# Joining the attention's last sums in PSUM, and router logits from blocks that are not yet normalised

## The diff under test

TensorE joins `g` and the message in a PSUM bank by two products with the identity, and VectorE adds the bank to `X` in one operation. In the same block TensorE turns each tile of `X`, ScalarE copies it out, and TensorE multiplies it with router weights that VectorE has scaled by gamma; the products stay in bank 4. Two sums over the rows of the scaled weights are made with a product by ones. In the router block four small VectorE operations form the logits from the products, the reciprocal deviations and these sums; ScalarE makes the normalised rows that are stored to the table; the router's own transposes, copies and products are gone.

```diff
-                    def add_msg(t, b):
-                        x = c.X[:, t, :].rearrange("p (h d) -> p h d", h=GH)
-                        v.tensor_tensor(x, x, msg[:, t, :].unsqueeze(1).to_broadcast([P, GH, GD]), ALU.add).then_inc(msg_added, 1)
-
-                    def add_g(t, b):
-                        dve.wait_ge(msg_added, t + 1)
-                        dve.wait_ge(g_ready, t + 1)
-                        v.tensor_tensor(c.X[:, t, :], c.X[:, t, :], g[:, b, :], ALU.add).then_inc(added, 1)
+                    dve.sem_inc(msg_ready, 1)
+                    dve.wait_ge(by_summed, 1)
...
+                    def add(t, b):
+                        dve.wait_ge(joined, t + 1)
+                        v.tensor_tensor(c.X[:, t, :], c.X[:, t, :], banks[b][0:P, 0:D], ALU.add).then_inc(added, 1)
...
-                    over_tiles(dve, (add_msg, 2), (add_g, 1), stats)
+                    over_tiles(dve, (add, 1), stats)
...
+                    def copy_t(t, b):
+                        act.wait_ge(turned, t + 1)
+                        wait_from(act, logits, t - 1)
+                        nc.scalar.activation(xT[:, b, :, :], banks[2 + b][:, 0:256].rearrange("p (k n) -> p k n", k=2)[:, :, 0:P], ACT.Copy).then_inc(t_ready, 1)
                     act.wait_ge(rs_ready, 1)
-                    over_tiles(act, scale)
+                    over_tiles(act, (scale, 3), copy_t)
...
+                @block.tensor
+                def _(pe):
...
+                    def join(t, b):
+                        wait_from(pe, added, t - 1)
+                        pe.wait_ge(g_ready, t + 1)
+                        o = banks[b][0:P, 0:D]
+                        mm(o, c.ident[0:P, 0:P], g[:, b, :], start=True, stop=False)
+                        mm(o.rearrange("p (h d) -> p h d", h=GH), c.ident[0:P, 0:P], msg[:, t, :].unsqueeze(1).to_broadcast([P, GH, GD]), start=False, stop=True).then_inc(joined, 1)
+
+                    def turn(t, b):
+                        pe.wait_ge(added, t + 1)
+                        wait_from(pe, t_ready, t - 1)
+                        for k in range(2):
+                            last = nc.tensor.transpose(banks[2 + b][:, k * 128:k * 128 + P], c.X[:, t, k * 128:(k + 1) * 128], c.ident[0:P, 0:P])
+                        last.then_inc(turned, 1)
+
+                    def logit(t, b):
+                        pe.wait_ge(t_ready, t + 1)
+                        for k in range(2):
+                            last = mm(banks[4][0:P, EXPERTS * t:EXPERTS * t + EXPERTS], xT[:, b, k, :], experts.w_by[:, 0, k, :], start=(t == 0 and k == 0), stop=(k == 1),
+                                      skip_group_check=True)
+                        last.then_inc(logits, 1)
+                    pe.wait_ge(msg_ready, 1)
+                    for t in range(-2, WIN):
+                        for step, lead in ((join, 2), (turn, 1), (logit, 0)):
+                            if 0 <= t + lead < WIN:
+                                step(t + lead, (t + lead) % 2)
...
+                order.then(v.tensor_tensor(shift[:, :, :], c.nmr[:, :].unsqueeze(2).to_broadcast(wide), w.rows[:, 0, :].unsqueeze(1).to_broadcast(wide), ALU.mult))
+                order.then(v.tensor_tensor(shift[:, :, :], shift[:, :, :], w.rows[:, 1, :].unsqueeze(1).to_broadcast(wide), ALU.add))
+                order.then(v.tensor_tensor(logit[:, :, :], c.rstd[:, :].unsqueeze(2).to_broadcast(wide),
+                                           banks[4][0:P, 0:EXPERTS * WIN].rearrange("p (t e) -> p t e", e=EXPERTS), ALU.mult))
+                order.then(v.tensor_tensor(logit[:, :, :], logit[:, :, :], shift[:, :, :], ALU.add))
                 for t in range(WIN):
-                    c.normalised(HN[:, t, :], t).then_inc(hn_ready, 1)
...
+                    nc.scalar.activation(HN[:, t, :], c.X[:, t, :], ACT.Identity, scale=c.rstd[:, t:t + 1], bias=c.nmr[:, t:t + 1]).then_inc(hn_ready, 1)
```

More of the change, by code:

```diff
@@ L1459, in attention_preparation, with attention_stage @@
     return Programs(sync=sync, vector=vector, gpsimd=gpsimd)
-def attention_stage(c, prepared, load_experts):
+def attention_stage(c, prepared, load_experts, experts):
     nc, A, banks = c.nc, c.A, c.banks
@@ L1723, in attention_stage @@
             rs, w_n2, g = ub("rs", [P, WIN]), ub("w_n2", [P, D]), ub("g", [P, 2, D])
-            scaled = ub("scaled", [P, 2, D])
-            landed, order_s, s_ready, exped, ms_ready, rooted, scaled_ready, g_ready, msg_added, stats_made, added, var_ready, std_ready, rs_ready = c.sem(
-                *("atc_" + n for n in ("landed", "order", "s_ready", "exped", "ms", "rooted", "scaled_ready", "g_ready", "msg_added", "stats_made", "added", "var", "std", "rs_ready")))
+            scaled, xT = ub("scaled", [P, 2, D]), ub("xT", [128, 2, 2, P])
+            landed, order_s, s_ready, exped, ms_ready, rooted, scaled_ready, g_ready, msg_ready, joined, stats_made, added, var_ready, std_ready, rs_ready = c.sem(
+                *("atc_" + n for n in ("landed", "order", "s_ready", "exped", "ms", "rooted", "scaled_ready", "g_ready", "msg_ready", "joined", "stats_made", "added", "var", "std", "rs_ready")))
+            by_ready, by_summed, turned, t_ready, logits = c.sem(*("atc_" + n for n in ("by_ready", "by_summed", "turned", "t_ready", "logits")))
             with nc.Block() as block:
@@ L1743, in _ @@
                     v.scalar_tensor_tensor(out=rs[:, :], in0=s, scalar=1.0 / D, in1=a, op0=ALU.mult, op1=ALU.add).then_inc(ms_ready, 1)
+                    for k in range(2):
+                        for i in range(2):
+                            last = v.tensor_scalar(experts.w_by[:, i, k, :], experts.w_r[:, k, :], experts.affine[:, i, k:k + 1], None, ALU.mult)
+                    last.then_inc(by_ready, 1)
                     dve.wait_ge(rooted, 1)
@@ L1759, in _ @@
                             order.then(v.tensor_tensor(msg[:, :, :], msg[:, :, :], part[:, :, :], ALU.add))
-                    def add_msg(t, b):
-                        x = c.X[:, t, :].rearrange("p (h d) -> p h d", h=GH)
-                        v.tensor_tensor(x, x, msg[:, t, :].unsqueeze(1).to_broadcast([P, GH, GD]), ALU.add).then_inc(msg_added, 1)
-                    def add_g(t, b):
-                        dve.wait_ge(msg_added, t + 1)
-                        dve.wait_ge(g_ready, t + 1)
-                        v.tensor_tensor(c.X[:, t, :], c.X[:, t, :], g[:, b, :], ALU.add).then_inc(added, 1)
+                    dve.sem_inc(msg_ready, 1)
+                    dve.wait_ge(by_summed, 1)
+                    sums = banks[5][0:P, 0:2 * EXPERTS].rearrange("p (i e) -> p i e", i=2)
+                    order.then(v.tensor_copy(experts.rows[:, 0, :], sums[:, 0, :]))
+                    order.then(v.tensor_tensor(experts.rows[:, 1, :], experts.b_r[:, :], sums[:, 1, :], ALU.add))
+                    def add(t, b):
+                        dve.wait_ge(joined, t + 1)
+                        v.tensor_tensor(c.X[:, t, :], c.X[:, t, :], banks[b][0:P, 0:D], ALU.add).then_inc(added, 1)
                     def stats(t, b):
@@ L1780, in scale @@
                         pool.wait_ge(scaled_ready, t + 1)
-                        wait_from(pool, added, t - 1)
+                        wait_from(pool, joined, t - 1)
                         nc.gpsimd.tensor_tensor(g[:, b, :], scaled[:, b, :], w_n2[:, :], ALU.mult).then_inc(g_ready, 1)
@@ L1798, in _ @@
                     c.root(act, var_ready, std_ready)
+                @block.tensor
+                def _(pe):
+                    mm = nc.tensor.matmul
+                    pe.wait_ge(by_ready, 1)
+                    for i in range(2):
+                        for k in range(2):
+                            last = mm(banks[5][0:P, EXPERTS * i:EXPERTS * i + EXPERTS], c.ones[:, 0:P], experts.w_by[:, i, k, :], start=(i == 0 and k == 0), stop=(k == 1),
+                                      skip_group_check=True)
+                    last.then_inc(by_summed, 1)
+                    def join(t, b):
[7 more added lines that the diff above has]
+                        wait_from(pe, t_ready, t - 1)
+                        for k in range(2):
+                            last = nc.tensor.transpose(banks[2 + b][:, k * 128:k * 128 + P], c.X[:, t, k * 128:(k + 1) * 128], c.ident[0:P, 0:P])
+                        last.then_inc(turned, 1)
+                    def logit(t, b):
+                        pe.wait_ge(t_ready, t + 1)
+                        for k in range(2):
+                            last = mm(banks[4][0:P, EXPERTS * t:EXPERTS * t + EXPERTS], xT[:, b, k, :], experts.w_by[:, 0, k, :], start=(t == 0 and k == 0), stop=(k == 1),
+                                      skip_group_check=True)
+                        last.then_inc(logits, 1)
[4 more added lines that the diff above has]
+                                step(t + lead, (t + lead) % 2)
@@ L1810, in __init__ @@
         self.w_r, self.b_r = sb("w_r", [128, 2, EXPERTS]), sb("b_r", [P, EXPERTS])
```

(18 more changed lines are left out.)

## The program it belongs to

```
xn = _layernorm(x)
# _L1_gnn_ref: tmp is (n, 64), repeated for 4 heads
out = broadcast(tmp[:, None, :], (n, heads, out_ch)).reshape(n, 256)
# _L1_mix_ref
h = xn + linear_attention(rmsnorm(xn, w_norm1), w_qkv, w_out, b_out)
mix = h + rmsnorm(h, w_norm2)
x = x + out + mix
# _L1_ffn_ref, on _layernorm(x)
xn = (x - mu) * rsqrt(var + EPS) * gamma + beta
logits = einsum('bsd,de->bse', xn, Wr) + br
top_vals, top_idx = top_k(logits, 2)
...
```

## The kernel as it stood

| what | us |
|---|---|
| median of three runs | 2661.85 |
| the profiled execution's own time | 2654.13 |
| its span | 2652.1 |
| joining pass over 25 tiles, 2244.54 to 2280.17 | 35.6 |
| last statistics and boundary, 2280.17 to 2283.90 | 3.7 |
| router's start to the first maximum, 2283.90 to 2316.20 | 32.3 |
| addition of the message, VectorE, mean of 25 | 0.806 |
| addition of `g`, VectorE, mean of 25 | 0.433 |
| statistics of one tile, VectorE, mean of 25 | 0.414 |
| addition with one operand in PSUM, VectorE, mean of 25 | 0.421 |
| scaling to `g`, GpSimd, mean of 25 | 0.728 |

### Its profile

How to read it: one execution, slowest core, us unless ns; L and a number is a source line. 1 busy time by engine, 2 the same in 40 slices (tenths; PEclk the granted TensorE clock), 3 DMA queues, 4 the chain that set the end, 5 groups by cost and what they waited for, 6 DMA issues and landing times. The chain is left out here.

```text
span 2652.1 us, 32737 instructions
## 1 busy us (share of the span) xinstructions
PE 1816.5 (68%) x7228; PEld 1262.9 (48%) x7228; DVE 1151.6 (43%) x2469; ACT 639.8 (24%) x1508; POOL 1451.3 (55%) x1555
## 2 busy tenths in 40 slices
PE   4776767766766665657666666636988984469992
PEld 2454545554444444443444444423556653456761
DVE  8687968535311111115211111157834447642223
ACT  2311111112311111114111111123413443414440
POOL 0277777772477777761777777752512362114441
PEclk9899999998888889898889899877969997569996
DMA  4333333332433333333333333320000150202225
GB/s 113 100 103 102 102 103 104 104 106 65 123 106 106 105 106 106 105 97 106 110 106 105 106 105 106 106 57 25 0 17 9 31 173 18 96 18 64 65 64 159
DMA packets 112713, 232.20 MB, mean 88 GB/s; under 512 B 32684, under 2 KB 64246, under 8 KB 112332
## 3 DMA queue, kind: packets, MB, share of 16 engines
q0 software_dynamic: 64544, 175.49, 23.3%
q1 hardware_dynamic: 47273, 51.94, 6.7%
q10 hardware_dynamic: 770, 3.20, 0.3%
HBM read 194.29 MB, written 36.24 MB: 87 GB/s over the span
## 5 line engine op out<-in xcount | busy, mean ns | idle before, releaser
L828 POOL DMA_INDIRECT ga_got<-table_y,slot_row x1176 | 1122.9, 955 | 466.9 <-issue 250.1
L853 PE MATMUL bank<-ga_got,ga_hot 128*125 x2928 | 827.2, 432 | 485.4 <-SPq L818 453.4
L853 PEld LDWEIGHTS bank<-ga_got,ga_hot 128*125 128x125 f32 x2928 | 584.2, 210 | 717.5 <-issue 630.3
L926 DVE TENSOR_TENSOR ga_hot<-bank,slot_dst 128x500 f32<-128x500 f32 (+1 forms) x372 | 248.3, 670 | 921.7 <-PE bank L853 889.0
L907 ACT ACTIVATE aggr<-bank 125x256 f32<-125x256 f32 x300 | 115.2, 384 | 1236.4 <-PE bank L853 1236.4
L2037 POOL DMA_INDIRECT table_ys<-ex_y,ex_dest x56 | 55.3, 988 | 117.6 <-DVE ex_y L2117 117.6
L2059 PE MATMUL bank<-ex_w,ex_xT 128*128 x224 | 107.0, 600 | 3.2 <-ACT ex_xT L2089 3.2
L2032 POOL DMA_INDIRECT ex_xs<-table_h,ex_token x56 | 54.3, 970 | 98.4 <-SPq L2026 81.6
L2076 PE MATMUL bank<-ex_w,ex_hT 128*128 x448 | 106.6, 381 | 1.6 <-ACT ex_hT L2099 1.0
L762 PE MATMUL bank<-me_w_rel,me_hT 128*125 128x512 f32 x200 | 97.7, 613 | 0.0
L667 POOL COPY HT<-me_hT 128x250 f32 (+1 forms) x50 | 24.2, 483 | 123.9 <-ACT me_hT L736 123.9
(11 more groups left out here) (377 smaller groups left out, 2675.5 us busy)
## 6 DMA issues: line engine op xcount, KB each, us to landing
ga_got<-table_y,slot_row POOLq DMA_INDIRECT x1176, 2.8
table_y<-me_y SPq DMA_DIRECT2D x50, 224.0 KB
ex_w<-in_L_ffn_W SPq DMA_DIRECT2D x16, 512.0 KB
table_y<-fr_y SPq DMA_DIRECT2D x25, 224.0 KB
ex_got<-table_ys SPq DMA_DIRECT2D x10, 560.0 KB
X<-in_x POOLq DMA_DIRECT2D x5, 625.0 KB, 10.0
table_x<-ata_xt SPq DMA_DIRECT2D x25, 113.8 KB
table_h<-ro_HN SPq DMA_DIRECT2D x5, 560.0 KB
```

Of the source, the lines that this page charges most:

```text
L828: nc.gpsimd.indirect_dma_start(got[:, t % RING, :], None, table_y, bass.IndirectOffsetOnAxis(ap=slots.row[:, t:t + 1], axis=0)).then_inc(g ...
L853: nc.tensor.matmul(sum_banks[:, bass.ds(bank, 1), :].rearrange("p o d -> p (o d)"), hot[:, QUAD * (step % HOTS) + i, :], got[:, bass.ds(sl ...
L926: v.tensor_tensor(hot[:, s:s + n, :], c.kept_f[:, 0:P].unsqueeze(1).to_broadcast(wide), slots.dst[:, pairs[0]:pairs[0] + n].unsqueeze(2).t ...
```

## On the chip

The kernel now needs 1.0% less time.

The changed kernel took 2633.85 us, the median of four runs (2629.47 to 2634.83), against 2661.06 us (2655.52 to 2661.89): a ratio of 0.9899, with a 95% interval of 0.9881 to 0.9917. Measured once more at a later time the ratio was 0.9907 (0.9891 to 0.9924). The profiled execution took 2629.47 us, with a span of 2627.7 us.

What follows compares the result with a forecast made beforehand. It took TensorE to set the pace: a 47 us loop, 3.7 us tail, 1.5 us logit operations and 0.3 us weights, 52.5 us, replace 71.7 us. Gain 19 us, giving 2643 us, range 2630 to 2660.

Steps and rivals of the forecast that it cites:

- the two passes overlap once both are on TensorE: Joining pass and router's pass, serial before within 71.7 us, were to run together on TensorE.
- TensorE then sets the pace: In the merged loop, VectorE keeps 0.42 and 0.41 us operations per tile; TensorE needs 1.6 us at full clock.
- the normalised rows go off the path: Making normalised rows moves to ScalarE, about 15 us beside VectorE's long indexing, outside the serial stretch.
- the loop, 47 us by the sum: Merged joining and router loop over 25 tiles: 45 us of tiles plus 2 us of fill and drain.
- statistics and boundary: Last statistics and block boundary after the loop, claimed at 3.7 us.
- the logit operations: Four small logit operations in the router block, claimed at 1.5 us.
- preparing the weights: Preparing the router weights, claimed to add 0.3 us to the path.
- the first three tiles: Start of the merged loop: about three tiles at half clock, 3.2 us each, before the clock rises.
- A later tile: Each of the 22 remaining loop tiles: 1.6 us at full clock, 1.03 for the join and 0.6 for the rest.
- fill and drain: Filling and draining the merged loop, claimed at 2 us.
- The strongest way to a slower kernel: Merged loop never gets full clock: 25 x 3.2 + 7.5 = 87.5 us against 71.7, ending at 2678 us; chance of slower 0.10.
- VectorE as the limit of the old pass: In the old joining pass, 35.6 us, VectorE was said to be the limit and TensorE idle.

## Review

### Why the prediction was right, and where its terms were off

**Main cause.** The kernel is 1% faster because the router's pass over the tiles (transposes, copies and logit products, 32.3 us ahead of the first maximum) no longer follows the joining pass but lies under it. The stretch from the finished message to the router's first maximum fell from 71.7 to 44.8 us. With the join's products left out, message and norm added on VectorE as before, and everything else of the change kept, the kernel took 2629.47 us against 2659.94 us before, a ratio of 0.9887; the changed kernel's ratio is 0.9899. With only the join in PSUM the ratio was 0.9985. A part of the gain hangs on the normalised rows being made on ScalarE, where they no longer stand ahead of the logits: with them on VectorE again the stretch was 52.7 us, 7.9 us longer, and the ratio 0.9925. The remaining 19.0 us of the stretch are there without that move.

**The direction and the time.** The prediction said 2643 us with a range of 2630 to 2660, and 19 us of gain; measured were 2633.85 us, near the lower end of the range, and 27.2 us. It said that the two passes overlap once both are on TensorE, that TensorE then sets the pace, that this one loop takes the place of the first pass and almost nothing that of the second, and that the normalised rows go off the path. These steps held, the length of the loop did not: with one more product of 256 columns in each tile the tile went from 1.51 to 1.95 us and the pass from 39.1 to 49.9 us, so TensorE has no slack; with the rows normalised on VectorE again the stretch up to the first maximum grew by 7.9 us.

**The term that was mis-sized: the loop, 47 us by the sum, 39.1 us in the trace.** The other terms were right within 0.3 us: statistics and boundary 3.7 us against 3.8, the logit operations 1.5 us (1.8 with the memset), preparing the weights 0.3 us (the pass starts at 2244.81 instead of 2244.54, with the block's first operation at 2226.46 instead of 2226.43). The normalised rows took 12.4 us on ScalarE instead of about 15, off the path. In the loop three things add up:
- For the first three tiles I had 3 x 3.2 = 9.6 us at the lower clock level. From the first join's start to the fourth's it was 2249.73 - 2244.81 = 4.9 us. The clock rose in the second join already, and the first tiles have joins only, as transposes and logits of a tile come a round or two later.
- A later tile was 1.6 us in the sum and 1.515 us in the trace, 22 x 0.085 = 1.9 us. From start to start the join took 0.94 us of it and the transposes and logit products 0.57 us. The sum had 1.03 us for the join, the duration of four such passes shown in the kernel before, and 0.6 us for the rest.
- For fill and drain I had 2 us; 22 tiles of 1.515 us after 2249.73 end at 2283.06, and line 174 starts at 2283.94, 0.9 us later.

Together that is 4.7 + 1.9 + 1.1 = 7.7 us of the 7.9 us by which the loop was shorter; the rest is rounding (9.6 + 35.2 + 2 is 46.8, not 47).

**The other side.** The strongest way to a slower kernel was that the mixed loop never gets the full clock. It did get it: 0.50 until 2246, a mean of 0.78 from there to 2250, 1.00 from then to the end of the pass. The page "TensorE: Matmul & The Clock Gate" of the Trainium skill says, in its Part 1 ("The HAM clock gate"), that activity releases the throttle and that the number of slow matmuls at the start is not fixed. The mixed loop agrees with the first. The packed narrow work does not, and there the measurement decides: TensorE was busy 6.00 of 6.00 us in the router block before, and 10.93 of 12.00 us under VectorE's additions, and stayed at 0.50. For the second, two traces of the changed kernel show a small difference: in both the clock rose in the second join, whose second product took 0.71 us in one and 0.80 us in the other.

**What the prediction didn't see: the join's part pays for nothing here.** It named VectorE as the limit of the old pass and took the join as part of what makes room. Room was there without it. Transposes and logit products were about 1.1 us a tile at the lower level in the packed router before, and VectorE's old work was 1.45 us, so they fit beneath it, though narrowly: laid there they kept TensorE busy 10.93 of 12.00 us, about 1.3 us a tile. Side by side on one chip the changed kernel took 2631.43 us, and the one with the joining on VectorE 2627.8 us, with passes of 39.2 and 36.1 us. The intervals of their ratios overlap (0.9891 to 0.9924 and 0.9883 to 0.9916), so by the whole time the join is worth nothing or costs a little. Taken alone the join does shorten the pass, from 35.6 to 29.0 us, as VectorE loses an operation and TensorE is otherwise idle. Under the router's work it only hands the limit from VectorE (1.45 us) to TensorE (1.51 us). The gains of the two parts don't add: in the stretch the join is worth 6.7 us alone, and loses 2.3 to 2.5 us on top of the other. About 0.4 of VectorE's 1.45 us a tile are no work of its own (an estimate from the rows): in the kernel before its message addition took 0.82 to 0.89 us beside GpSimd's multiplication, and 0.42 us when it started first. Whether moving that multiplication would shorten the pass was not tried.

**Where the profiled spans and the stretch part ways.** The stretch lost 26.9 us, the profiled spans differ by 24.4 us. Of the missing 2.5 us, 0.3 us lie ahead of the pass, and 2.2 us behind the experts' first gather, in code that isn't touched: 292.3 us before and 294.5 us after. From 6.8 to 11.8 us behind that gather the granted clock was 0.94 before and 0.50 after. But the same part took 292.8 to 296.0 us in the traces of the other kernels and of the changed kernel's second execution (295.5 us), the kernel with only the join in PSUM having the longest, so 2.2 us are no more than the scatter from one execution to the next. Whether the later rise of the clock makes up the 2.2 us was not shown.

### What to carry to other kernels

When two passes over the same tiles follow each other and their limits are different engines, the gain is in laying one beneath the other, which here meant multiplying blocks that aren't normalised yet and putting mean and deviation in afterwards on 200 elements a partition. Ask of each part of such a change what it is worth with the other part present: a part that shortens a pass alone can lengthen it when the engine to which it moves the work has got the other pass too. To size the pass, add up the busy time of each engine per tile at the clock that it will have, and count the first tiles by the steps that they really contain.

### What the runs showed of the hardware

- Being packed didn't lift TensorE's clock here. With transposes and 8-column products alone, under VectorE's additions, it was busy 10.93 of 12.00 us at granted clock 0.50 through a pass of 36 us. With the join's four 256-column passes in each tile between the same transposes and products it went from 0.50 to 1.00 within the second join, and stayed there with 6.00 of 6.00 us busy. In the kernel with the join alone it was 1.00 in the pass and 0.50 when the router began 3.8 us after it, with TensorE idle between. No run separates the width of the passes from what else differs between the two streams.
- VectorE's message addition, both inputs in SBUF, took 0.42 us when it started on an idle GpSimd (2247.73, the multiplication following at 2247.89 and then taking 0.84 us), and 0.83 to 0.90 us when a GpSimd multiplication of 0.73 us was already running (from 2252.06, the addition from 2252.18 with 0.89 us). These are times of the kernel with the joining on VectorE. The addition with one input in PSUM stayed at 0.42 us beside the same 0.73 us multiplication, as these lines of the changed kernel's timeline show:

```profile
2276.68 0.73 POOL L1788 TENSOR_TENSOR atc_g<-atc_scaled,atc_w_n 125x256 f32<-125x256 f32 x1 [0.72 <-PE bank L1826]
2276.76 0.42 DVE L1774 TENSOR_TENSOR X<-X,bank 125x256 f32 x1 [0.74 <-PE bank L1826]
```

The page "SBUF — State Buffer" of the Trainium skill, section "Who interferes with whom", says that a VectorE instruction with two SBUF inputs contends with a GpSimd instruction that reads SBUF, and that one with at most one SBUF input, outside the 2-port modes, doesn't. The traces agree on both sides: 0.89 against 0.42 us with two, 0.42 us beside the same multiplication with one.
